# Pairwise field interactions: the output rows of two quads stored together

### What is the reference?

```python
PAIRS = list(combinations(range(32), 2))      # 496 pairs
v_i = feature_emb[:, idx_i, :]                # [4096, 496, 64]
v_j = feature_emb[:, idx_j, :]
proj = einsum('bpe,pfe->bpf', v_i, W)         # W: [496, 64, 64]
out = proj * v_j                              # [4096, 496, 64]
```

### What does the change do?

The table of stores is written anew: groups 0 and 1 go out together after quad 1, groups 2 and 3 after quad 3, then groups 12 to 15, groups 4 and 5 after quad 5, groups 6 and 7 after quad 7, then groups 8 to 11. Six stores a tile replace ten; the row of a store (what one partition sends) has 30,208, 26,112, 7,168, 22,016, 17,920 and 23,552 bytes, where those of single groups had 8,448 to 15,616. VectorE waits for a store at the first step of every second quad.

```diff
-STORES = []
-for _h in range(QUADS):
-    STORES.append((out_col(2 * _h, 2 * _h + 1), (61 - 4 * _h) * EMBED, _h))
-    if _h == 3:
-        STORES.append((out_col(24, 25), COLS - out_col(24, 25), _h))
-    if _h == 7:
-        STORES.append((out_col(16, 17), out_col(24, 25) - out_col(16, 17), _h))
+STORED_GROUPS = [(0, 2, 1), (2, 4, 3), (12, 16, 3), (4, 6, 5), (6, 8, 7), (8, 12, 7)]
+
+
+def group_col(g):
+    return out_col(2 * g, 2 * g + 1) if g < GROUPS else COLS
+
+
+STORES = [(group_col(a), group_col(b) - group_col(a), h) for a, b, h in STORED_GROUPS]
 STORE_OF_GROUP = [next(n for n, (a, cols, _) in enumerate(STORES) if a <= out_col(2 * g, 2 * g + 1) < a + cols)
                   for g in range(GROUPS)]
...
-                    if not first and step == 0:
+                    if not first and step == 0 and h % 2 == 0:
                         dve.wait_ge(stored[STORE_OF_GROUP[h]], 16 * t)
```

### What did one profiled run look like?

One profiled execution on the slowest core, in us unless ns is written; L12 is line 12 of the kernel. 1 busy time (PEld: TensorE's weight loads), 2 busy tenths in 40 slices (PEclk: granted clock), 3 DMA queues, 4 the chain that ended last, 5 costly groups with the idle time before them and its releaser, 6 DMA issues.

```text
span 1361.6 us, 17290 instructions
## 1 busy us (share of the span) xinstructions
PE 1080.4 (79%) x5376; PEld 647.7 (48%) x5376; DVE 876.8 (64%) x1152; ACT 329.2 (24%) x321; POOL 603.6 (44%) x262
## 2 busy tenths in 40 slices
PE   8888877977878878779877788777887778877782
PEld 5554544544445545445444355444454444544451
DVE  6676656765666766667656667566676656756572
ACT  3222222222222322222222122222222222322220
POOL 3454344543444544445444445434454334543442
PEclk9898889988899888899888898888988889988896
DMA  9999999999999999999999999999999999999997
GB/s 383 431 427 421 430 420 424 425 421 428 423 425 423 421 420 425 419 418 402 418 414 429 413 392 411 415 410 411 414 392 414 424 415 393 416 391 423 415 419 301
DMA packets 53002, 562.18 MB, mean 413 GB/s; under 512 B 5888, under 2 KB 5888, under 8 KB 12032
## 3 DMA queue, kind: packets, MB, share of 16 engines
q1 hardware_dynamic: 48528, 529.55, 92.6%
q10 hardware_dynamic: 4464, 32.51, 5.9%
HBM read 41.94 MB, written 520.09 MB: 413 GB/s over the span
## 4 chain that ended last, share of the span: by engine, by line
DMA 55%; PE 30%; POOL 5%; issue 3%; ACT 2%; SPq 1%; DVE 1%; POOLq 0%; DVEq 0%
DMA out<-stage 54%; PE products L299 27%; POOL stage L243 5%; PE products L287 3%; ACT stage L274 2%; SPq L218 1%; DVE stage L361 1%; DMA x_rows<-x 0%; DVEq L359 0%; POOLq L138 0%; SPq L217 0%; POOLq L238 0%; POOLq L241 0%; POOLq L166 0%
## 5 line engine op out<-in xcount | busy, mean ns | idle before, releaser
L299 PE MATMUL products<-w,x_turned 64*128 64x512 f32 (+7 forms) x4864 | 1005.7, 550 | 237.9 <-DVE stage L361 231.8
L361 DVE TENSOR_TENSOR stage<-products,x_rows 128x1024 f32<-128x1024 f32 (+4 forms) x1152 | 876.8, 829 | 458.7 <-DMA out<-stage 313.4
L243 POOL TENSOR_TENSOR stage<-stage,x_rows 128x1024 f32<-128x1024 f32 x256 | 602.9, 2360 | 733.8 <-ACT stage L274 733.8
L299 PEld LDWEIGHTS products<-w,x_turned 64*128 64x128 f32 x4864 | 581.1, 198 | 605.0 <-DVE stage L361 328.7
L274 ACT ACTIVATE stage<-products 128x1024 f32<-128x1024 f32 x256 | 262.3, 1025 | 947.6 <-PE products L299 538.1
L287 PEld LDWEIGHTS products<-identity,x_rows 128*128 128x128 f32 x512 | 66.6, 162 | 81.1 <-DVE stage L361 50.4
L287 PE MATMUL products<-identity,x_rows 128*128 128x128 f32 x512 | 82.4, 313 | 16.4 <-DMA x_rows<-x 14.5
L252 ACT ACTIVATE x_turned<-products 128x1024 f32<-128x1024 f32 x64 | 65.7, 1027 | 58.2 <-PE products L287 57.6
L252 ACT ACT_TABLE_LOAD x1 | 1.3, 1283 | 0.7 <-PEq L384 0.7
L233 POOL TENSOR_SCALAR_AFFINE_SELECT identity<-identity 128x128 f32<-128x128 f32 x1 | 0.3, 294 | 0.2 <-POOL identity L231 0.2
L231 POOL MEMSET identity<- 128x128 f32 x1 | 0.2, 205 | 0.3 <-POOLq L384 0.3
## 6 DMA issues: line engine op xcount, KB each, us to landing
out<-stage SPq DMA_DIRECT2D x32, 2944.0 KB, 23.8
out<-stage SPq DMA_DIRECT2D x32, 1952.0 KB, 24.7
out<-stage SPq DMA_DIRECT2D x32, 1824.0 KB, 26.3
out<-stage SPq DMA_DIRECT2D x32, 1696.0 KB, 26.0
out<-stage SPq DMA_DIRECT2D x32, 1568.0 KB, 26.5
out<-stage SPq DMA_DIRECT2D x32, 1440.0 KB, 20.5
out<-stage SPq DMA_DIRECT2D x32, 1312.0 KB, 20.4
out<-stage SPq DMA_DIRECT2D x32, 1184.0 KB, 18.3
```

What stands on the lines that cost most here:

```text
L243: nc.gpsimd.tensor_tensor(here, here, x_of(h, buffer, "both", step * PLACES, PLACES), MULT) \
L299: done = nc.tensor.matmul(products[:, slot, half, place * EMBED:place * EMBED + n], x_turned[rows, buffer, TURNED_AT[i // 2], :], w[rows, ...
L361: done = nc.vector.tensor_tensor(stage_of(h, kind, step * PLACES + place, places), products_of(slot_of(buffer, n), kind, place, places), x ...
```

### How fast was the old version?

| | |
|---|---|
| Median of 3 runs | 1367.14 us |
| The profiled execution, its span | 1363.42 us, 1361.6 us |
| Busy: PE, DVE, ACT, POOL | 79%, 64%, 24%, 44% |
| DMA queues q1 (W, stores) and q10 (x) | 92.6%, 5.9% of 16 engines |
| HBM read, written | 41.94 MB, 520.09 MB; 413 GB/s over the span |
| DVE idle until a store of `stage` landed | 313.4 us |
| PE idle until DVE had freed a slot | 231.8 us |
| Chain that ended last: DMA, PE | 55%, 30% |

### Faster or slower?

New time over old: 0.9873, so faster.

The changed kernel takes 1345.29 us (median of 4 runs, 1345.06 to 1345.60), the kernel before 1367.14 us (median of 4 runs, 1361.16 to 1368.69): a ratio of 0.9873, 95% interval 0.9845 to 0.9902. It is 22 us faster, and outside the range that was forecast. The two profiled executions differ by 18.2 us of span (1361.6 and 1343.4).

What follows compares the result with a forecast made beforehand. DMA transfers were taken as the bound. Fewer packets would save at most 4.6 us, likely about 1; late engines would lose nothing, start and end move the same bytes: 1365.5 us, range 1352 to 1377.

Steps and rivals of the forecast that it cites:

- A packet costs at most about 4 ns, 4.6 us in all, likely about 1.: On the DMA engines: own cost per packet; 1,152 fewer per engine save at most 4.6 us, likely about 1.
- three stretches: DMA rates per busy share: 423 GB/s at middle-length rows, 427 at short, 426 at 23 KB; claimed flat within 1%.
- The late ones lose nothing.: At a tile's last store: late DMA engines still have nearly 20 us of queued work, so later issue costs them nothing.
- Later issue may starve the queue.: Two-quad stores issued 4 to 5 us later starve late engines, about 0.4 us a tile, giving 1380 us; slower 0.24.
- the other side: On the DMA engines: one late because of its packets would gain, to about 1350 us; faster 0.36.

### Why was the prediction wrong?

It said 1365.5 us, 1352 to 1377, with most weight on no change (0.40); the kernel took 1345.29 us in place of 1367.14.

**The main cause.** Most of the gain is not the price of the packets that were saved, but DMA engines that no longer fall behind when the load of the next x meets the stores of quads 4 to 7. In the kernel before, while the other engines read x, two engines sent 3 to 7 rows one after another at about twice their usual time (rows of 11,520 bytes in 828 to 900 ns, otherwise 432) and lost 1.1 to 2.6 us in each of the last 15 loads; where the engine farthest behind lost 2.6 us, the tile took 43.0 us in place of 41.5. With that load left out, ten stores take 1281.38 us and six take 1274.76: 6.6 us apart, where with the load they are 22 us apart (17 to 18 in later runs of the kernel before, 1362 to 1363 us). With only quads 4 to 7 stored in pairs, which saves half of the packets, the kernel takes 1348.33 us, 14.8 us below the kernel before beside it. In the traces the tiles add up: the kernel before takes 41.47 us a tile at first, and 42.26 us on average over its 15 tiles from 651.3 to 1285.2 us; the changed one takes 41.24 us. About 30 tiles x 0.22 us, the packets' price, and 15 x 0.79 us, the late engines, are 6.6 + 11.9 = 18.5 us; the two spans differ by 18.2.

**"A packet costs at most about 4 ns, 4.6 us in all, likely about 1."** That packets have a small price of their own was right; the central value was too small, and the bound, though near what was measured, did not follow. It compared three stretches as if rows of middle length, short rows and rows of 23 KB went out in them. By the packets' sizes they were rows of 10,496, 15,616 and 14,592 bytes. By our estimate, a rate that is flat within 1% over those leaves room for some 12 ns a packet, 14 us in all; that 4.6 us came so near is luck. The packets of the traces say it closely: a median of 272 ns for 7,168 bytes and 1,119 ns for 30,208, so 36.8 ps a byte and 8.5 ns beside the bytes, of which 3 to 4 ns overlap with the next packet. About 5 ns, 1,024 rows an engine and 128 counts of 9 ns with the same overlap make some 6 us; 6.6 were measured. Stretches of 2 us, whose shares reach 1.08, were too coarse to tell 1 ns from 5.

**"The late ones lose nothing."** This is the step that failed. The forecast took the late engines' pace as given, put its change at nothing, and asked only whether their queue would run dry. Some 12 of the 18 us between the two traces are that pace. It did not ask what makes an engine late, nor whether others would join it. The trace had a sign of it: the kernel before moved 423 GB/s from 150 to 610 us, and 410 from 700 to 1160 us, with the same stores and the same loads in both. Something grew with time, and a saturated queue with a falling rate is not explained by its bytes. (Not all of the drop is longer tiles: the changed kernel falls to 419 with even ones.) The counts of each store show what: at tile 5 one engine is 6.4 us behind and the next 2.6; at tile 15 three are 7.2, 9.9 and 10.0 behind, and soon one of the newcomers sets the end of each tile. A store lands when the last of 16 engines has counted, so the whole kernel goes at that engine's pace.

**The x load and the stores.** In the trace of the kernel before, the packets of a late engine, the slow one, alternate between x and a store during that load: x at 755.486 us, a row of 11,520 bytes at 755.792, x at 756.251, a row at 756.573. The Trainium skill's page "DMA: Bandwidth & Descriptors", section "Queues, rings and completion order", states that an engine takes turns between its queues, a packet at a time; the trace agrees in that order, and there a turn is one row. The alternation itself loses little: a row of x and a row of 11,520 bytes took 0.765 us, where alone they take 0.309 and 0.432. The loss is on two other late engines, whose rows went out one after another with no x of their own between, each at about double time, until their own reading of x began; that is more than taking turns explains. The second-latest engine needed up to 16.86 us for the stores of quads 4 to 7 with the x load between, where 11.9 + 2.5 = 14.4 us are the sum of the packets. With rows of 18 and 22 KB it was 15.66 us at the worst and came back to 14.40: from tile 8 on the 15 engines ahead lost some 0.6 us a load in two rows each and the latest next to nothing, so that the gap no longer grew. Why an engine's rows take double time beside the others' reading of x, why in the kernel before two engines have so many such rows, and why with larger rows every engine but the slow one has two, these runs do not show.

**"Later issue may starve the queue."** This was named as the way to a slower kernel, and half of it is real. With ten stores, issued in pairs at the later times, the kernel took 1371.57 us, 0.8% longer than the kernel before measured with it, and the further engines fell behind sooner. The larger rows more than paid for it. That an engine late because of its packets would gain, to about 1350 us, was in the forecast as the other side. Its time was the nearer guess, but its reason, the packets, is the smaller part of the gain.

**A part that was not shown.** The kernel before scatters from 1352.3 to 1368.7 us, the changed one from 1345.1 to 1345.6, and without x both stay within 0.4 us. Its shortest runs lie 7 us above the changed kernel, about what the packets' price alone would give; but no trace of such a run was taken, so that the further engines stayed in time there is a guess.

### What carries over to other kernels?

When a DMA queue is saturated, look at each DMA engine and not only at the mean share: compare an early stretch with a late one, and the first with the last of a store's 16 counts. A rate that falls while the work repeats can be the sign of single engines that fall behind, and here the last one set the pace. A load on a second queue that meets many small stores can be what throws engines back; larger rows just there were worth nearly twice as much here (11.9 us) as the saved packets themselves (6.6 us).

### What did the runs show of the hardware?

- One DMA engine is slower than the others in the traces of the kernel before, of the changed one and of those without x: in the kernel before its stores of 15.6 KB rows take 4.75 us where the others need 4.64 (2%). It falls to 7 to 12 us behind, the engines ahead run dry, and from then on its pace is the kernel's, unless another engine falls farther behind. The trace does not say whether it is the same engine each time.
- While x was read on a second queue, the rows that an engine sent just before its own reading of x began took about double time in the kernel before: 8,448 bytes in 625 ns (otherwise 319), 10,496 in 775 (394), 11,520 in 851 (432), medians of the lengthened rows. Most engines had one such row in a load, two of them 3 to 7; the slow engine's rows kept their time.
- Reading x in one burst behind the stores, with all engines at it together, moved 261 to 274 GB/s at a full share, where stores move about 425. The x packets then took 461 ns on average with six stores, against 311 in the changed kernel, where x has a queue of its own.
- A packet's own price is about 5 ns, a count's some 6 ns: a store of 128 rows costs each engine about 8 x 5 + 6 = 46 ns, and four stores less a tile should by this estimate save 0.18 us; 0.22 were measured.
